# One loop for a graph network's output network, layer normalisation and first relation products

**Profile.** The page is one execution under the profiler, slowest core; times in us unless marked ns, Lnnn a source line. Parts: engine busy times, 40 slices in busy tenths (PEclk is TensorE's granted clock), DMA queues, the critical chain, the costliest instruction groups (busy, mean ns, idle before and its releaser), DMA issues. The chain is left out here.

```text
span 10856.5 us, 242713 instructions
## 1 busy us (share of the span) xinstructions
PE 7944.7 (73%) x43444; PEld 5354.4 (49%) x43445; DVE 6009.6 (55%) x17919; ACT 3730.7 (34%) x11591; POOL 6962.7 (64%) x7270
## 2 busy tenths in 40 slices
PE   2688888888897977777777677777877555555554
PEld 2566677666675444444455444444444333333333
DVE  7877777877898356666666533333333233333332
ACT  4788888888001333333333322222222000000000
POOL 4577777777000027777777767777777577777775
PEclk8799999999997988888888777777677555555555
DMA  7433333332674554444444544444444411111115
GB/s 211 141 75 76 75 75 76 76 75 61 171 188 118 238 183 103 102 102 102 102 102 102 89 102 105 104 105 105 105 105 105 61 52 52 52 52 52 52 52 84
DMA packets 1044461, 1083.62 MB, mean 100 GB/s; under 512 B 470715, under 2 KB 801016, under 8 KB 1031603
## 3 DMA queue, kind: packets, MB, share of 16 engines
q0 software_dynamic: 225280, 456.18, 20.2%
q1 hardware_dynamic: 687892, 559.67, 17.1%
q10 hardware_dynamic: 131231, 67.13, 2.4%
HBM read 566.94 MB, written 521.79 MB: 100 GB/s over the span
## 5 line engine op out<-in xcount | busy, mean ns | idle before, releaser
L1719 POOL DMA_INDIRECT got<-relation_products,idx x5280 | 5056.4, 958 | 3001.3 <-issue 1413.5
L1827 PE MATMUL ps_a<-hotw,got 128*128 128x128 f32 x10560 | 2241.0, 378 | 1858.3 <-DMA got<-relation_products,idx 1712.5
L1827 PEld LDWEIGHTS ps_a<-hotw,got 128*128 128x128 f32 x10560 | 1907.4, 271 | 2379.0 <-issue 2379.0
L1167 POOL DMA_INDIRECT messages_by_src_block<-msg,pos x1760 | 1733.0, 985 | 622.3 <-issue 537.6
L1742 DVE TENSOR_TENSOR acc<-acc,ps_a 128x512 f32 x880 | 604.1, 686 | 1882.2 <-PE ps_a L1827 1881.9
L1816 PE MATMUL ps_y<-wl,hT 128*128 x1760 | 1401.3, 890 | 0.0
L1742 DVE TENSOR_TENSOR acc_odd<-acc_odd,ps_a 128x512 f32 x440 | 302.4, 687 | 1488.3 <-PE ps_a L1827 1484.5
L1733 DVE TENSOR_SCALAR hotw<-iota,loc,wgt 128x128 f32<-128x128 f32 x3520 | 984.9, 366 | 12.2 <-PEq L185 12.2
L237 PE MATMUL ps_a<-zerob,onesb 1*128 1x512 bf16 x1760 | 824.3, 468 | 102.0 <-issue 76.9
L1662 ACT ACTIVATE idx<-row 128x8 int32 (+1 forms) x666 | 138.5, 209 | 2177.0 <-PE ps_a L1827 2160.5
L1681 ACT ACTIVATE yst<-ps_y 128x512 f32<-128x512 f32 x880 | 525.4, 597 | 883.9 <-PE ps_y L1816 704.5
(11 more groups left out here) (257 smaller groups left out, 13060.0 us busy)
## 6 DMA issues: line engine op xcount, KB each, us to landing
relation_products<-yst SPq DMA_DIRECT2D x880, 256.0 KB
relation_products<-yst SPq DMA_DIRECT2D x100, 1024.0 KB, 3.9
got<-relation_products,idx POOLq DMA_INDIRECT x5280, 2.5
rec<-edges_by_dst_block SPq DMA_DIRECT2D x1760, 33.5 KB
msg<-messages_by_src_block SPq DMA_DIRECT2D x880, 64.5 KB, 1.9
msg<-messages_by_src_block ACTq DMA_DIRECT2D x880, 64.5 KB, 2.0
edges_by_dst_block<-rec SPq DMA_DIRECT2D x103, 536.0 KB, 3.7
messages_by_src_block<-msg,pos POOLq DMA_INDIRECT x1760
```

The source lines that it names most:

```text
L1167: e.indirect_dma_start(out=msgs, out_offset=bass.IndirectOffsetOnAxis(ap=pos[h][:, k:k + 1], axis=0), in_=msg[h][:, k, :], in_offset=None, ...
L1719: e.indirect_dma_start(out=got[b % DEEP][:, k, :], out_offset=None, in_=yrows, in_offset=bass.IndirectOffsetOnAxis(ap=idx[b // 2][:, at:at ...
L1827: mm = e.matmul(ps_a[h][:, bass.ds(slot[k], P)], got[b][:, k, :], hotw[h][:, k, :], start=False, stop=True, skip_group_check=True)
```

**Old kernel.**

| | value |
| --- | --- |
| median time of 3 runs | 10,866.35 us |
| the profiled execution: time, span | 10,858.2 us, 10,856.5 us |
| busy over the span: PE, PEld, DVE, ACT, POOL | 7944.7, 5354.4, 6009.6, 3730.7, 6962.7 us |
| message sums end, output network's first transfer issued (L1357) | 3367.00 us |
| last group's sum of squares starts (L1346); first weight transfer of the products stage issued (L1454) | 3526.74 us; 3529.20 us |
| first transpose of the products stage (L1569) | 3536.04 us |
| next stage's first weight transfer issued (L1454 again) | 3959.09 us |

**Computes.**

```python
h = relu(layernorm(x))
agg = segment_sum(h_in[idx_j] * Wij, idx_i)            # continuous-filter messages
x = x + ssp(agg @ W_out1 + b_out1) @ W_out2 + b_out2   # output network
h = relu(layernorm(x, eps=1e-5))
for i in range(3):                                     # relational layers
    mean = segment_mean(h[src], tgt * 16 + edge_type)  # per node and relation
    h = einsum('nrd,rdo->no', mean, W[i]) + h @ root[i] + bias[i]
    if i < 2: h = relu(h)
x = x + h
```

**Change tried.** The output network, the normalisation and layer 0's products become one unrolled loop. In each step it works on three groups: group n's relation and root products and their copies, group n+1's second product, residual, statistics, scaling and transposes, and group n+2's first product and softplus. Mean and variance come from `bn_stats` and `bn_aggr`, and 1/sqrt(variance + eps) is exp(-0.5 ln(...)) on ScalarE, with one table set loaded by hand ahead of the loop. `bo2` is added to the loaded x on GpSimd. The root product is 512 columns wide, one per group. The output buffers `yst` and the loaded x are three deep; `hx` is gone. The output network's weights are loaded during the message sums, layer 0's relation weights at the loop's start. The products stage is left for layers 1 and 2 only (`if layer:`), with unchanged code for them. The removed lines are those of L1300 to L1425 and the `layer == 0` branches of L1445 to L1593 above; the added ones, cut to the core:

```diff
         wl = sb("wl", [P, R * P])
         wr = sb("wr", [P, P])
         bl = sb("bl", [P, 1])
+        wo1, wo2, bo2 = sb("wo1", [P, P]), sb("wo2", [P, P]), sb("bo2", [P, P])
+        bo1, half, epst = sb("bo1", [P, 1]), sb("half", [P, 1]), sb("epst", [P, 1])
+        s_wo = sem("mlp_weights_loaded")
...
                     rounds(e, STEPS, DEEP, lambda g, i, b: load(e, g, i, b, 0))
+                    e.dma_start(wo1[:, :], w_o1).then_inc(s_wo, 16)
+                    e.dma_start(wo2[:, :], w_o2).then_inc(s_wo, 16)
+                    e.dma_start(bo1[:, :], b_o1.rearrange("(f a) -> f a", a=1)).then_inc(s_wo, 16)
+                    e.dma_start(bo2[:, :], b_o2.rearrange("(a f) -> a f", a=1).broadcast_to([P, P])).then_inc(s_wo, 16)
...
-        hx = sb("hx", [P, NBP, P], c=normed)
...
+            RING = 3
...
+            xl = [sb(f"xl{h}", [P, G, P], c=c) for h in range(RING)]
             x1 = [sb(f"x1_{h}", [P, G, P], c=c) for h in range(2)]
+            stats = sb("stats", [P, G, 6], c=c)
+            moments = sb("moments", [P, G, 2], c=c)
+            logvar = sb("logvar", [P, G], c=c)
+            rstd = sb("rstd", [P, G], c=c)
+            hn = sb("hn", [P, G, P], c=c)
+            hT = [sb(f"hT{h}", [P, NW], c=c) for h in range(2)]
+            yst = [sb(f"yst{h}", [P, R * P], c=c) for h in range(RING)]
             ps_v = psum("ps_v", [P, NW], c=c)
             ps_o = psum("ps_o", [P, G, P], c=c)
+            ps_t = psum("ps_t", [P, G, P], c=c)
+            ps_r = psum("ps_r", [P, NW], c=c)
+            ps_y = [psum(f"ps_y{q}", [P, 512], c=c) for q in range(4)]
...
+                    def store_products(m):
+                        b = m % RING
+                        e.wait_ge(s_yv, 2 * (m + 1))
+                        e.wait_ge(s_ya, 2 * (m + 1))
+                        e.dma_start(ytabs[0][m * P:(m + 1) * P, :], yst[b][:, :]).then_inc(s_out[b], 16)
+                    load_x(0)
+                    load_x(1)
+                    load_weights(e, 0)
+                    for n in range(-1, NGR):
+                        if known(n + 3):
+                            load_x(n + 3)
+                        if known(n):
+                            for m in blocks(n):
+                                store_products(m)
+                        if known(n + 1):
+                            store_x1(n + 1)
                     for h in range(2):
...
+                @block.gpsimd
+                def _(e):
+                    for n in range(NGR):
+                        h = n % RING
+                        e.wait_ge(s_x[h], 16 * (n // RING + 1 + (n == NGR - 1)))
+                        e.tensor_tensor(xl[h][:, :, :], xl[h][:, :, :], over_groups(bo2[:, :], P), ALU.add).then_inc(s_xb, 1)
+                @block.tensor
+                def _(e):
+                    def first_product(n):
+                        wait(e, s_pos, n)
+                        wait(e, s_abs, n)
+                        e.matmul(ps_v[:, :], wo1[:, :], acc[:, n * NW:(n + 1) * NW], start=True, stop=True).then_inc(s_vp, 1)
+                    def second_product(n):
+                        e.wait_ge(s_act, n + 1)
+                        wait(e, s_x1, n)
+                        for k in range(G):
+                            mm = e.matmul(ps_o[:, k, :], act[:, k * P:(k + 1) * P], wo2[:, :], start=True, stop=True)
+                        mm.then_inc(s_op, 1)
+                    def turn(n):
+                        e.wait_ge(s_hn, n + 1)
+                        wait(e, s_hT, n)
+                        for k in range(G):
+                            mm = e.transpose(ps_t[:, k, :], hn[:, k, :], identf[:, :])
+                        mm.then_inc(s_tr, 1)
+                    def root(n):
+                        wait(e, s_root, n)
+                        e.matmul(ps_r[:, :], wr[:, :], hT[n % 2][:, :], start=True, stop=True).then_inc(s_rp, 1)
+                    def relations(m):
+                        n, k = divmod(m, G)
+                        for q in range(4):
+                            wait(e, (s_yv, s_ya)[q % 2], 2 * m - 1 + q // 2)
+                            e.matmul(ps_y[q][:, :], hT[n % 2][:, k * P:(k + 1) * P], wl[:, q * 512:(q + 1) * 512],
+                                     start=True, stop=True).then_inc(s_yp, 1)
+                    e.wait_ge(s_wo, 64)
+                    for n in range(-2, NGR):
+                        if known(n + 1):
+                            second_product(n + 1)
+                        if known(n):
+                            if n == 0:
+                                e.wait_ge(s_w, 48)
+                            e.wait_ge(s_hT, n + 1)
+                            for m in blocks(n)[0:2]:
+                                relations(m)
+                        if known(n + 2):
+                            first_product(n + 2)
+                        if known(n):
+                            root(n)
+                            for m in blocks(n)[2:3]:
+                                relations(m)
+                        if known(n + 1):
+                            turn(n + 1)
+                        if known(n):
+                            for m in blocks(n)[3:4]:
+                                relations(m)
                 @block.scalar
                 def _(e):
+                    def copy_out(m, q):
+                        wait(e, s_out[m % RING], 16 * (m // RING))
+                        e.wait_ge(s_yp, 4 * m + q + 1)
+                        e.activation(yst[m % RING][:, q * 512:(q + 1) * 512], ps_y[q][:, :], ACT.Copy).then_inc(s_ya, 1)
+                    def spread(n):
+                        e.wait_ge(s_mom, n + 1)
+                        wait(e, s_rstd, n)
+                        e.activation(logvar[:, :], moments[:, :, 1], ACT.Ln, bias=epst[:, 0:1]).then_inc(s_lv, 1)
+                        e.wait_ge(s_lv, n + 1)
+                        wait(e, s_hn, n)
+                        e.activation(rstd[:, :], logvar[:, :], ACT.Exp, scale=-0.5).then_inc(s_rstd, 1)
...
+                    def positive(n):
+                        e.wait_ge(s_tr, n + 1)
+                        wait(e, s_yp, 4 * G * (n - 1))
+                        e.activation(hT[n % 2][:, :], ps_t[:, :, :].rearrange("p k f -> p (k f)"), ACT.Relu).then_inc(s_hT, 1)
+                    def keep_root(n):
+                        e.wait_ge(s_rp, n + 1)
+                        e.activation(acc[:, n * NW:(n + 1) * NW], ps_r[:, :], ACT.Identity, bias=bl[:, 0:1]).then_inc(s_root, 1)
+                    e.preload_act_table_set("natural_log_exp_and_others")
+                    e.wait_ge(s_wo, 64)
+                    for n in range(-2, NGR):
+                        here = list(blocks(n)) if known(n) else []
+                        if here:
+                            copy_out(here[0], 1)
+                            copy_out(here[0], 3)
+                        if known(n + 1):
+                            spread(n + 1)
+                        if here:
+                            copy_out(here[1], 1)
+                            copy_out(here[1], 3)
+                        if known(n + 2):
+                            distance(n + 2)
+                        if here:
+                            keep_root(n)
+                        if here[2:]:
+                            copy_out(here[2], 1)
+                        if known(n + 2):
+                            exponent(n + 2)
+                        if here[2:]:
+                            copy_out(here[2], 3)
+                        if known(n + 2):
+                            logarithm(n + 2)
+                        if known(n + 1):
+                            positive(n + 1)
+                        if here[3:]:
+                            copy_out(here[3], 1)
+                            copy_out(here[3], 3)
...
                 @block.vector
                 def _(e):
+                    def residual(n):
+                        e.wait_ge(s_op, n + 1)
+                        e.wait_ge(s_xb, n + 1)
+                        wait(e, s_keep[n % 2], 16 * (n // 2))
+                        e.tensor_tensor(x1[n % 2][:, :, :], ps_o[:, :, :], xl[n % RING][:, :, :], ALU.add).then_inc(s_x1, 1)
+                    def statistics(n):
+                        e.wait_ge(s_x1, n + 1)
+                        wait(e, s_mom, n)
+                        for k in range(G):
+                            ins = e.bn_stats(stats[:, k, :], x1[n % 2][:, k, :])
+                        ins.then_inc(s_st, 1)
+                    def aggregate(n):
+                        e.wait_ge(s_st, n + 1)
+                        wait(e, s_lv, n)
+                        for k in range(G):
+                            ins = e.bn_aggr(moments[:, k, :], stats[:, k, :])
+                        ins.then_inc(s_mom, 1)
+                    def normalise(n):
+                        e.wait_ge(s_rstd, n + 1)
+                        wait(e, s_tr, n)
```

(243 more changed lines are left out.)

95 lines of the change are left out of this document (12 added, 83 removed).

**Outcome.** Faster: a run takes 1.5% less time than it did.

The changed kernel took 10,703.3 us (median of 4 runs, 10,699.42 to 10,705.36) where the kernel before took 10,867.31 (4 runs, 10,858.64 to 10,875.55): ratio 0.9847, 95% interval 0.9835 to 0.9860, so 164 us less. The profiled execution took 10,699.42 us, its span is 10,697.7.

A forecast was written before the change was run, and what follows sets the result against it. The prediction took TensorE at full clock to bound the merged loop: 448 us of groups, a lead of 14 and a tail of 6 make 468 in place of 592, saving 124 us. It forecast 10,742 us, range 10,722 to 10,785.

The forecast's parts named there:

- TensorE bounds the loop: In the merged loop, VectorE's and ScalarE's work was to run under TensorE's products, leaving TensorE's sum at full clock.
- TensorE's sum per group, 18.3 us: In the merged loop, TensorE's work for a group of four blocks at full clock: 18.3 us, times 24.5 groups.
- 16 relation products: In each loop group, TensorE's relation products: 4 x 3.45 = 13.8 us.
- root product: In each loop group, one product 512 wide, put at about the first product's time: 0.9 us.
- second product, four of 128 columns: In each loop group, the output network's second product: half to nearly all of 1.91 us, about 1.5.
- four transposes: In each loop group, TensorE's four transposes: about 1.1 us.
- lead of 14: Before the steady loop, serial product, softplus, product, statistics and transposes, with relation weights loading underneath: about 14 us.
- steady part of 448: The merged loop between lead and tail: 18.3 us a group times 24.5 groups, 448 us.
- tail of 6 us: Behind the merged loop, a last copy and store: about 6 us.
- two waits for weights, of 5 and 7 us: Waits for the output network's weights, 5 us, and for the relation weights, 7 us, were to go.
- DMA share of about 0.75: In the merged loop, the shorter time was to raise the stores' share of the DMA engines from 0.60 to about 0.75.
- The rival, a loop held at the 0.59 of the output network: Mixed loop granted only 0.59 clock: 31 us a group, kernel about 11,050 us; slower was given 0.02.

**Why the prediction was right in direction and wrong in size.**

**The main cause.** The change took 164 us off the 10,867 us. In the traces the gain lies between the end of the message sums and the first gather of layer 0 (593.5 us before, 431.0 after). There the old kernel had TensorE idle in three ways: behind VectorE in the output network (TensorE busy 89.98 of 160 us), while two sets of weights came, and for 0.43 us in every block of the products. The new loop has it busy in 407.00 of 407.00 us at a granted clock of 1.00. Cutting the new loop in two again, output network first and products second with every other part of the change kept, gave 10,778.4 us where the kernel before took 10,885.33 on that chip, with 487.9 us in the stretch. So the overlap of the two halves is worth 57 us by the traces (62 by the times), and 106 us come from halves that had become shorter in themselves.

**Of those 106 us, 42 are a wait that the forecast had not seen.** In the old products stage a block took 4.20 us, and the forecast named no wait in it: it read the stage as bound by TensorE, busy in 394.61 of 416 us. But VectorE scaled the next block's rows after both of its copies, and the transpose waited for them. With the scaling moved between the two copies and nothing else changed, the kernel before took 10,851.5 us where it took 10,893.57 on that chip, 42 us less, and a block took 3.77 us. The busy share hid it: a record of matmuls is longer than the distance to the next start (3.60 us against 3.43 for a block's relation products), and that tail of 0.17 us covered part of each wait. From the first transposes to the first gather this took the stage from 424.2 to 379.6 us. With the halves of the new loop cut apart it is 367.1 us, and 11 us of that last step are the 98 transposes of 0.11 us, which are then made in the first half.

**The other 48 us lie ahead of the first relation products** (169.3 us before, 120.9 with the loop cut in two). The output network's weights are there at the start: the first product came 5.7 us after the message sums (3366.72 to 3372.45), and comes 0.3 us after them now (3370.37 to 3370.69). The 8.6 us between the last group's sum of squares and the first transpose, most of them a wait for the relation weights, are gone. The output network itself went from 155.0 to 120.5 us. VectorE bounds it in both forms, and its work fell from 141.54 us to 107.95, although it took over the scaling of the rows; how much of this is the statistics instruction and how much the bias moved to GpSimd, no run isolates.

**TensorE bounds the loop: right.** The forecast put VectorE's and ScalarE's work under TensorE's. With 12 us more VectorE work in 150 us (the old five passes of statistics) the kernel kept its ratio, 0.9845 against 0.9847.

**TensorE's sum per group, 18.3 us: the step that failed.** It is 16.79 us. The forecast added up TensorE's work for a group of four blocks term by term; here are its terms, and what was measured by the distance from one start to the next:

| | forecast | measured |
| --- | --- | --- |
| 16 relation products | 13.8 | 13.74 |
| first product | 1.0 | 0.86 |
| root product | 0.9 | 0.86 |
| second product, four of 128 columns | 1.5 | 0.89 |
| four transposes | 1.1 | 0.44 |
| group | 18.3 | 16.79 |

The two terms of narrow matmuls are off by 0.61 and 0.66 us, which is most of the 1.5. The transposes were put at 1.1 us, near four times the 0.33 us of a single record; four in a row take 0.44 us of TensorE's time, 0.11 each, and their common record is 0.60 us. The second product was put between half and nearly all of the 1.91 us of its record in a stretch granted 0.59 of the clock; at 1.00 it takes 0.89 us, under half of that. The Trainium skill ("TensorE: Matmul & The Clock Gate", sections "Single matmul latency" and "Back-to-back issue gap") keeps the two measures apart: for a single bf16 matmul at full clock it gives a fixed 166 ns of latency on top of the time in which the columns stream, and for a stream of matmuls it says that the gap is what counts. By that page the forecast should have summed gaps. The trace, of float32 matmuls, agrees (0.60 - 0.44 = 0.16 us), with the reserve that the profile models the ends of matmul records.

**The total.** From the first product to the next stage's first transfer the forecast had a lead of 14, a steady part of 448 and a tail of 6 us: 468. Measured are 15.4 (3370.69 to 3386.09), 408.7 (to 3794.81) and 5.4 us (to 3800.23): 429.5. The 39 us between the two are the 39 us by which the time was missed, and all of them are in the steady part, that is in the group's sum.

**The weights, the stores and the clock.** The forecast said that two waits for weights, of 5 and 7 us, would go, and they went. It expected a DMA share of about 0.75; it is 0.73 at 279 GB/s, and no store holds TensorE up. That the share came out is partly luck: the old stages' transfers (0.28 of 160 us and 0.60 of 416 us) spread over the forecast's own 448 us make 0.66, and only over the 408.7 us that the loop took 0.72. The rival, a loop held at the 0.59 of the output network, did not come: the granted clock, 0.66 over the first 20 us of the loop, is 1.00 from there on, with TensorE never idle. The output network of the loop cut in two was granted 1.00 from 3400 to 3440 us too, with TensorE busy 26.57 of the 40 us, so 0.59 did not belong to that work as such.

**The width of the root product: worth nothing.** With four products of 128 columns in its place the ratio was 0.9851, within the measurement of 0.9847, and TensorE spent 0.89 us where it spent 0.86. The forecast had claimed no gain for it.

**What to carry to other kernels.**

Price TensorE's work by the distance from one start to the next in an unbroken row of matmuls, not by the length of their records and not from a stage at the lower clock. When an engine looks 95% busy, set its period against the sum of such distances: here 4.20 against 3.77 us, and moving one instruction on VectorE between two copies took 42 us off. When two stages with different limits are merged, ask first what each would take if it were well arranged: here that was nearly two thirds of the gain (106 of 162.5 us), and once TensorE is the limit, savings on the others (the statistics instruction) buy nothing.

**What was not expected of the hardware.**

VectorE is slowed while GpSimd works beside it. The timeline of the changed kernel at the loop's start and in a steady group:

```profile
3373.96 2.93 POOL L1402 TENSOR_TENSOR xl<-xl,bo 128x512 f32<-128x512 f32 x2 [653.49 <-DMA xl<-in_x_dram]
3374.15 1.61 DVE L1569 TENSOR_TENSOR act<-act,soft 128x512 f32<-128x512 f32 x1 [0.63 <-ACT soft L1484]
...
3602.50 0.68 DVE L1569 TENSOR_TENSOR act<-act,soft 128x512 f32<-128x512 f32 x1
...
3611.34 1.27 POOL L1402 TENSOR_TENSOR xl<-xl,bo 128x512 f32<-128x512 f32 x1 [15.61 <-DMA xl<-in_x_dram]
...
3611.98 1.48 DVE L1556 TENSOR_SCALAR hn<-x,moments,rstd 128x128 f32<-128x128 f32 x4
```

VectorE's addition of 512 columns takes 0.68 us alone and took 1.61 while GpSimd added its bias; the four scaled passes took 1.48 us beside it, and 1.11 us without it (at 3393.74). The Trainium skill ("SBUF — State Buffer", section "Who interferes with whom") describes an exclusive lock on a port pair that the two engines share, which a VectorE instruction with two inputs in SBUF contends for with a GpSimd instruction that reads SBUF; the addition, which has two such inputs, agrees with that. It costs the steady loop nothing, since TensorE sets its pace; at the loop's start, where the chain is serial, it is most of a microsecond once. Where VectorE is the limit it costs more: in the output network of the loop cut in two the four scaled passes took 2.07 us beside GpSimd's addition (at 3485.00) and 1.12 without it (at 3490.12), and that group took 5.12 us where most take 4.37.
